# Row statistics moved from a pass over reloaded rows into the first stage, and three steps of the last stage moved

## The chip, the cores and the metric

The kernel runs on one core of one Trainium2 chip. The time is the device time of that core in microseconds (us), from one launch to its end. Times of single instructions, waits and busy shares come from one profiled execution, which took 5380.17 us as a whole, with a span of 5378.4 us from the first instruction to the last.

## The reference, cut to what matters

Two blocks follow each other, over 32 batches of a 128 x 1024 float32 matrix x and a context of the same shape.

```python
# block 1: attention over chunks of 64 columns of the context, 8 heads, projected
out = attention(ctx, ctx, ctx, W_in, b_in, W_out, b_out) * mask + x
mu  = mean(out, axis=2); var = mean(square(out - mu), axis=2)
y   = (out - mu) * rsqrt(var + 1e-5)          # statistics of each row of 1024
# block 2: p = first 3 rows of the context, K = 30 nearest columns of each column
idx = top_k(2 p.p - |p|^2 - |p'|^2, 30)
feat = spherical(p[idx] - p)                  # rho, theta, phi
h   = lrelu(bn(feat @ W1)); h = lrelu(bn(h @ W2)); h = lrelu(bn(h @ W3))
att = softmax(h, over the 30)                 # bn: over all batches, columns and ranks
return y + einsum(y[idx], att)
```

The batch normalisations need sums over all batches, so block 2 has two barriers over the whole input. Of block 1 only the row statistics (mean and variance of each of the 128 rows) matter for the change.

## The kernel before, in words

The kernel has three stages, and each engine runs its own program in order; semaphores tie them together.

**Stage A** (`stage_a`) goes over the 32 batches. In each, TensorE makes the distances of eight tiles of 128 columns, ScalarE moves them to SBUF (`pd_sb`), and VectorE searches each tile in four rounds of MAX8, FIND_INDEX8 and MATCH_REPLACE8 over 1024 values; tiles go in pairs t = 0, 2, 4, 6, with rounds r = 0 to 3. Into the same program go the attention (VectorE's maximum `largest`, ScalarE's exponentials, GpSimd's `normalise`), and the gathering of the neighbours' points of the batch before. VectorE writes the digits of the found indices (`digits`, L848 to L856) in the pairs t = 2 and t = 6, after round 2. GpSimd makes block 1's sum `y_s` (`rows`, L1103 and L1105): the first half of the columns in its tile 5, the second half in tile 1 of the next batch. SyncE then stores it to DRAM (`y_spill`). The stage ends with a tail that has the spherical coordinates.

**Stage B** (`stage_b`) makes the first two normalised layers over all batches: a long loop of 5 chunks of 1536 columns with TensorE products, ScalarE moves and VectorE leaky sums, then layer 3. Beside it, SyncE loads each batch's y back from DRAM, and ScalarE makes its row statistics: `row_total` (a pass with a running sum, L1332) and `row_spread` (the mean, and a pass of squares, L1337 and L1339), seven batches to a chunk.

**Stage E** (`stage_e`) goes over the batches again, in two halves q = 0 and 1 of 512 columns each; half number n is 2b + q. A half has eight groups g of 16 columns. For each group VectorE makes a one-hot tile (`oh`, L1846) in a ring of 4, TensorE multiplies it with the attention weights (`attend`, L1918), and ScalarE copies the result (`moved`, L1689). Between the groups TensorE multiplies the copied tiles of the half before with the transposed y (`gathered`, L1932), which is complete only behind group 7. Then VectorE may `add` the normalised y to that result (L1833), for which it waits on the semaphore `o_ready`. At the start of each half TensorE transposes the rows of the next half (`turn_pairs`, L1897), ScalarE copies them (L1674), and VectorE begins the next half's weights with them (`heat`, L1802). VectorE also carries the softmax of batch b + 2 in the half q = 1 (`soft`: at g = 2, 3, 6 and 7), whose exponential is ScalarE's (`exponent`, L1662), its last product and two digit cuts (L1773, L1739, L1740) in q = 0 at g = 0, and ScalarE the normalisation of y (`normalise`, L1651). The order is written out by hand in the `emit` function of each engine.

Of the kernel before, what the change touches and what calls it, by code (L numbers as in the profile page):

```python
# [15 lines left out]
ALU = mybir.AluOpType  # L16
# [8 lines left out]
P = 128  # L25
# [8 lines left out]
QUADS = 2  # L34
# [91 lines left out]
def build(nc, x, ctx, mask, w_in, b_in, w_out, b_out, w1, g1, b1, w2, g2, b2, w3, g3, b3, consts, out):  # L126
    y_dram = nc.dram_tensor("y_spill", [B, C, T], F32, kind="Internal").ap()
    with ExitStack() as whole:
        def held(name, shape, dt=F32):
            return whole.enter_context(nc.sbuf_tensor(name, shape, dt))  # L130

        cst = held("cst", [P, NCONST])
        con = {n: cst[:, a:b] for n, (a, b) in _at.items()}
        planes = held("planes", [P, 3, N])
        idx_all = held("idx_all", [P, N], U16)
        row_mean = held("row_mean", [P, B])
        row_dev = held("row_dev", [P, B])
        last_bn = held("last_bn", [P, 2])
        sums = held("sums", [P, 3, STRETCHES])
        wts = dict(w1b=held("w1b", [P, 6, 2, 3]), gb1=held("gb1", [P, 2, 6]), w2b=held("w2b", [P, 3, 6]),  # L140
                   gb2=held("gb2", [P, 2, 3]), w3b=held("w3b", [P, 3]), gb3=held("gb3", [P, 2]))
        weights = (w1, g1, b1, w2, g2, b2, w3, g3, b3)
        stage_a(nc, x, ctx, mask, w_in, b_in, w_out, b_out, consts, y_dram, cst, con, planes, idx_all,
                sums, wts, weights)
        stage_b(nc, con, planes, sums, last_bn, wts, y_dram, row_mean, row_dev)
        stage_e(nc, con, planes, idx_all, row_mean, row_dev, last_bn, y_dram, out)


def stage_a(nc, x, ctx, mask, w_in, b_in, w_out, b_out, consts, y_dram, cst, con, planes, idx_all, sums, wts, weights):
    OHR = 3  # L150
    XR = 97
    with ExitStack() as st:
# [48 lines left out]
        y_s = sb("y_s", [P, 2, HALF])  # L201

# [37 lines left out]
        y_ready = sem("y_ready")  # L240
        bits_ready = sem("bits_ready")
# [580 lines left out]
        def _(dve):  # L822
# [37 lines left out]

            def emit(b, j, par, first, last):
# [4 lines left out]
                for t in range(0, TILES, 2):  # L866
                    s = b * TILES + t
                    for r in range(RANKS):
# [23 lines left out]
                        if t == 2 and r == 2 and not first:  # L892
                            digits(b - 1, 1 - par, 1)
                        if t == 6 and r == 2:
                            digits(b, par, 0)

# [11 lines left out]
            digits(B - 1, 1, 1)  # L908

# [66 lines left out]
        def _(pool):  # L976
# [70 lines left out]
            def emit(b, j, par, first, last):  # L1047
                second = isinstance(b, int) and b == 1
                steps = Steps((b - 1) * GSTEPS - (0 if first or second else len(slot_groups[0]) * 4))
                for t in range(TILES):  # L1050
# [32 lines left out]
                    if t == 4 and not last:  # L1083
# [5 lines left out]
                        squares_split(b + 1, 1 - par, misc_base(b) + (12 if first else 16))  # L1089
            def normalise(s, t):  # L1090
# [60 lines left out]
            gather(B - 1, 1, 1, range(GROUPS), steps)  # L1151
            pool.wait_ge(g_done, B * NG)


def stage_b(nc, con, planes, sums, last_bn, wts, y_dram, row_mean, row_dev):
# [10 lines left out]
    YRING = 3  # L1166
    ROW_STEPS = 3
    with ExitStack() as st:
# [16 lines left out]
        with ExitStack() as s2:  # L1185
# [10 lines left out]
            y_s = sb2("y_back_s", [P, YRING, T])  # L1196
            row_sum = sb2("row_sum", [P, B])
# [13 lines left out]
            y_back = [sem2(f"c_y_back{i}") for i in range(YRING)]  # L1211
            row_step = sem2("c_row_step")
# [23 lines left out]

            @block.sync
            def _(sp):
                for b in range(B):
                    if b >= YRING:  # L1240
                        sp.wait_ge(row_step, (b - YRING) * ROW_STEPS + 4)
                    sp.dma_start(y_s[:, b % YRING, :], y_dram[b]).then_inc(y_back[b % YRING], 16)

# [46 lines left out]
            def _(act):  # L1290
# [21 lines left out]
                rows_behind = ((0, 1), (2,), (3,), (4, 5), (6,))  # L1312
                ROWS_PER = 7
# [15 lines left out]
                def row_total(b):  # L1329
                    act.wait_ge(y_back[b % YRING], (b // YRING + 1) * 16)  # L1330
                    rows = y_s[:, b % YRING, :]
                    a.activation(rows, rows, ACT.Identity, accum_out=row_sum[:, b:b + 1]).then_inc(row_step, 1)  # L1332

                def row_spread(b):
                    rows = y_s[:, b % YRING, :]
                    act.wait_ge(row_step, max(b * ROW_STEPS - 1, 1))
                    a.activation(row_mean[:, b:b + 1], row_sum[:, b:b + 1], ACT.Identity, scale=-1.0 / T).then_inc(row_step, 1)  # L1337
                    act.wait_ge(row_step, b * ROW_STEPS + (2 if b == B - 1 else 3))
                    a.activation(rows, rows, ACT.Square, bias=row_mean[:, b:b + 1], accum_out=row_dev[:, b:b + 1]).then_inc(row_step, 1)  # L1339

                def row_stats(b):
                    if b < B:
                        row_total(b)
                    if 0 < b <= B:
                        row_spread(b - 1)

                first(0)
                for c in range(NC):
                    for j in range(MADE):
                        move(c * MADE + j)  # L1350
                        for r in rows_behind[j]:
                            row_stats(c * ROWS_PER + r)
# [174 lines left out]
def stage_e(nc, con, planes, idx_all, row_mean, row_dev, last_bn, y_dram, out):  # L1527
# [5 lines left out]
    with ExitStack() as st:  # L1533
# [106 lines left out]
        def _(act):  # L1640
            a = nc.scalar
            act.wait_ge(ln_step, 1)
            a.activation(rstd[:], row_dev[:], ACT.Sqrt, scale=1.0 / T, bias=epsc[:]).then_inc(sd_ready, 1)
# [47 lines left out]
            def emit(b, j, par, last, further):  # L1691
                for q in range(QUADS):
# [4 lines left out]
                    for g in range(NGR):  # L1697
# [3 lines left out]
                        if g == 2 and q == QUADS - 1 and further:  # L1701
# [3 lines left out]
                        if g == 3 and q == QUADS - 1 and not last:  # L1705
# [16 lines left out]
        def _(dve):  # L1722
# [8 lines left out]
            v.tensor_tensor(nmr[:], row_mean[:], rstd[:], ALU.mult).then_inc(ln_step, 1)  # L1731
# [103 lines left out]
            def emit(b, j, par, last, further):  # L1835
                for q in range(QUADS):
                    n = b * QUADS + q
                    dve.wait_ge(pairs_ready, n + 1)
                    for g in range(NGR):
# [8 lines left out]
                        if g == 2 and passed(n - 1):  # L1848
# [133 lines left out]
```

## Time and profile before

| | before |
|---|---|
| three runs, median | 5377.02 us (5375.8 to 5380.17) |
| the profiled execution, whole and span | 5380.17 us, 5378.4 us |
| mean granted clock of TensorE | 0.904 of full |
| busy: TensorE, VectorE | 4301.0 us (80%), 5185.1 us (96%) |
| busy: ScalarE, GpSimd | 3928.0 us (73%), 2495.9 us (46%) |
| stage A with its tail, B, E (by VectorE's rows) | to 3885.6, to 4203.8, to 5378.4 us |
| loads of y in stage B | 32 of 512 KB |

A busy share says how long an engine was at work in the whole span, not that it set the time: a stage's pace is set by the engine that has no idle time in that stage, or by a wait that comes back in each round. In the page's slices VectorE stands at 9 tenths or more nearly throughout, and TensorE does so only in the last 8 of 40.

### The profile page before, as it was taken

To read this page: it belongs to the slowest core of one execution; us is meant where nothing else is said; L and a number is where in the kernel's file an instruction comes from. 1 tells how busy PE (TensorE), PEld (TensorE's weight loads), DVE (VectorE), ACT (ScalarE), POOL (GpSimd) and SP (SyncE) were. 2 spreads that over 40 slices of the span, in tenths; PEclk is the share of its full clock that TensorE was granted. 3 is DMA by queue.
4 is the path that set the end of the run, shared out by engine and by line. 5 is a ranking of instruction groups with operands and counts; after the bars stand their busy time and mean duration, and the time that the engine had idled before them with its cause. 6 is when DMAs were issued, how large, how long until landed. Compare 5 with 4: busy or idle time off the path is not lost. (4 is left out here: it accounts for less than half of the span.)

```text
span 5378.4 us, 152862 instructions
## 1 busy us (share of the span) xinstructions
PE 4301.0 (80%) x62610; PEld 2637.6 (49%) x63182; DVE 5185.1 (96%) x7564; ACT 3928.0 (73%) x9456; POOL 2495.9 (46%) x3012
## 2 busy tenths in 40 slices
PE   6777787777787877878778877784186699999999
PEld 2444444444444444444444444442032577777777
DVE  7999999999999999999999999998998999999998
ACT  3677777777777777777777777776476677777776
POOL 3566676666676666766767666664100000000000
PEclk7899999999999998989998989986598799999999
DMA  1001000010000000000100001000021001010100
GB/s 32 17 17 33 17 17 17 17 33 17 17 17 17 28 22 17 18 17 17 33 17 17 17 17 33 18 9 5 12 78 35 23 29 34 32 34 28 34 32 28
DMA packets 140072, 129.32 MB, mean 24 GB/s; under 512 B 105840, under 2 KB 106352, under 8 KB 139248
## 3 DMA queue, kind: packets, MB, share of 16 engines
q1 hardware_dynamic: 139376, 119.51, 7.4%
q8 instruction: 502, 8.22, 0.6%
q14 instruction: 194, 1.59, 0.1%
HBM read 85.93 MB, written 33.55 MB: 22 GB/s over the span
## 5 line engine op out<-in xcount | busy, mean ns | idle before, releaser
L878 DVE MAX8 vals<-pd_sb 128x8 f32<-128x1024 f32 x1024 | 1204.8, 1218 | 64.1 <-ACT pd_sb L590 64.1
L590 ACT ACTIVATE ohT<-oh_ps 128x512 bf16<-128x512 f32 x1920 | 1152.7, 615 | 154.0 <-PE oh_ps L484 130.0
L883 DVE FIND_INDEX8 idx<-vals,pd_sb 128x8 uint16<-128x1024 f32 x1024 | 1249.7, 1224 | 0.0
L505 PEld LDWEIGHTS g_ps<-tparts,ohT 128*128 128x128 bf16 x23040 | 860.7, 98 | 366.9 <-issue 124.5
L505 PE MATMUL g_ps<-tparts,ohT 128*128 128x24 bf16 x23040 | 875.8, 175 | 88.4 <-issue 34.5
L885 DVE MATCH_REPLACE8 pd_sb<-vals,pd_sb 128x1024 f32<-128x1024 f32 x768 | 933.3, 1215 | 0.0
L729 ACT ACTIVATE sS<-s_ps,mx 128x64 f32<-128x64 f32 x2048 | 608.9, 327 | 252.3 <-DVE mx L900 251.6
L1918 PEld LDWEIGHTS e_a_ps<-planes,e_oh 120*128 120x128 bf16 x24576 | 677.7, 97 | 223.0 <-issue 111.2
L484 PE MATMUL oh_ps<-bitsT,code 128*128 128x512 bf16 x1348 | 574.4, 430 | 214.0 <-ACT bitsT L747 126.9
L1689 ACT COPY e_at<-e_a_ps 128x512 f32<-128x512 f32 x512 | 548.4, 1071 | 255.7 <-PE e_a_ps L1918 251.6
L409 PE MATMUL pd_ps<-ctx_s 128*128 128x512 f32 x1024 | 635.1, 705 | 86.3 <-ACT pd_sb L590 84.2
L1918 PE MATMUL e_a_ps<-planes,e_oh 120*128 120x32 bf16 x24576 | 689.5, 177 | 13.7 <-DVE e_oh L1846 13.7
L1846 DVE TENSOR_TENSOR e_oh<-e_pairs,e_iotan 120x2048 bf16<-120x2048 bf16 x512 | 621.1, 1219 | 1.7 <-PE e_a_ps L1918 1.7
L1092 POOL TENSOR_TENSOR sS<-sS,rs 128x512 f32<-128x512 f32 x256 | 266.8, 1042 | 758.5 <-DVE rs L904 758.4
L1024 POOL TENSOR_TENSOR gsb<-gsb 128x240 f32<-128x240 f32 (+2 forms) x1152 | 554.7, 482 | 90.3
L1116 POOL TENSOR_TENSOR kz<-kt,cst 128x1024 f32<-128x1024 f32 x256 | 486.8, 1902 | 180.9 <-ACT kt L590 173.6
L484 PEld LDWEIGHTS oh_ps<-bitsT,code 128*128 128x128 bf16 x1920 | 189.1, 101 | 751.4 <-ACT ohT L590 299.2
L1932 PE MATMUL e_o_ps<-e_at,e_xT 128*128 128x512 f32 x1024 | 548.3, 628 | 0.2 <-ACT e_at L1689 0.2
L590 ACT ACTIVATE pd_sb<-pd_ps,nxx 128x512 f32<-128x512 f32 x512 | 365.2, 713 | 226.5 <-PE pd_ps L411 226.0
L1021 POOL TENSOR_TENSOR gsb<-gsb,hi1h 128x480 f32<-128x480 f32 x384 | 443.4, 1155 | 68.9 <-ACT gsb L671 68.9
L729 ACT ACTIVATION_READ_ACCUMULATOR sS<-s_ps,mx 128x1 f32 x2048 | 452.6, 221 | 0.0
L442 PE MATMUL s_ps<-xp,negs 32*64 32x512 bf16 x512 | 111.3, 431 | 390.7 <-ACT sS L729 387.8
(278 smaller groups left out, 6699.7 us busy)
## 6 DMA issues: line engine op xcount, KB each, us to landing
ctx_s<-in_ctx SPq DMA_DIRECT2D x32, 512.0 KB, 4.7
maskb<-in_mask_Bx1x_ff SPq DMA_DIRECT2D x32, 512.0 KB, 6.4
x_s<-in_x SPq DMA_DIRECT2D x32, 512.0 KB, 5.6
y_spill<-y_s SPq DMA_DIRECT2D x32, 512.0 KB, 3.0
y_back_s<-y_spill SPq DMA_DIRECT2D x32, 512.0 KB, 3.2
e_y<-y_spill SPq DMA_DIRECT2D x32, 512.0 KB, 3.7
out<-e_o SPq DMA_DIRECT2D x64, 256.0 KB, 2.4
table<-in_ctx SPq DMA_DIRECT2D x96, 4.0 KB, 5.8
```

What stands on the lines that cost most here:

```text
L409: nc.tensor.matmul(pd_ps[:], ctx_s[:, par, bass.ts(t, P)], ctx_s[:, par, bass.ts(h, HALF)], start=True, stop=False)
L484: nc.tensor.matmul(oh_ps[k % 2][:], code[:, k % KT, :], bitsT[:, k // KT, :], start=True, stop=True).then_inc(oh_ready, 1)
L505: m = nc.tensor.matmul(found_ps[gi % 2][:, k % GK, t, :], ohT[:, k % OHR, bass.ts(t, P)], tparts[:, par, part, :], start=(part == 0), stop ...
L590: return nc.scalar.activation(dst, src, func, scale=scale, bias=bias)
L729: m = nc.scalar.activation(sS[:, t % 2, hd, :], s_ps[:, hd, :], ACT.Exp, bias=mx[:, t % 2, hd:hd + 1], accum_out=rs[:, t % 2, hd:hd + 1])
L878: nc.vector.max(vals[:, i, :], pd_sb[:, (t + i) % RING, :]).then_inc(topk_step, 1)
L883: found = nc.vector.max_index(idx16[:, par, t + i, 8 * r:8 * r + 8], vals[:, i, :], work)
L885: nc.vector.match_replace(work, vals[:, i, :], work, REMOVED).then_inc(topk_step, 1)
L1024: steps(nc.gpsimd.tensor_tensor(sums[:, :, 0:width], sums[:, :, 0:width], sums[:, :, width:2 * width], ALU.add))
L1689: a.copy(dst, a_ps[g % 2][:]).then_inc(a_moved, 1)
L1846: v.tensor_tensor(oh[pp, g % RING], low.to_broadcast([QCOLS, NB // 2, LO, 2]), row.to_broadcast([QCOLS, NB // 2, LO, 2]), ALU.is_equal).th ...
L1918: m = nc.tensor.matmul(a_ps[g % 2][:, i].rearrange("p t e -> p (t e)"), oh[pp, g % RING, i // 2, :, i % 2], spr[q][pp, part, :, (g * NB + ...
```

## The change

It does three things.

1. The row statistics move to stage A. VectorE gets `row_stats(b, h)`: a BN_STATS over each half row of `y_s` as soon as it is complete, and behind the second half a BN_AGGR that gives mean and variance of the row. GpSimd copies the two numbers into `stats_all`, which replaces `row_mean` and `row_dev`. They stand behind the digits on VectorE, at t = 2 and t = 6, and behind tile 5's work on GpSimd.
2. Stage B loses the loads of y, the ring for them and ScalarE's row passes. Stage E takes the variance as it is, and makes the sign of the mean itself.
3. In stage E, `add` moves from g = 2 to g = 0 on VectorE; on ScalarE `exponent` moves from g = 2 to g = 5 and `normalise` from g = 3 to g = 2.

```diff
@@ stage_a, tiles and semaphores
+        bnst = sb("bnst", [P, 2, 6])
+        mv = sb("mv", [P, 2])
+        bn_step = sem("bn_step")
+        mv_ready = sem("mv_ready")
+        mv_kept = sem("mv_kept")
@@ stage_a, vector
+            def row_stats(b, h):
+                dve.wait_ge(y_ready, b * 2 + h + 1)
+                nc.vector.bn_stats(bnst[:, h, :], y_s[:, h, :]).then_inc(bn_step, 1)
+                if h == 1:
+                    if not (isinstance(b, int) and b == 0):
+                        dve.wait_ge(mv_kept, b)
+                    gate(dve, bn_step, b * 2 + 2, dve_gates)
+                    nc.vector.bn_aggr(mv[:], bnst[:].rearrange("p h s -> p (h s)")).then_inc(mv_ready, 1)
+
                         if t == 2 and r == 2 and not first:
                             digits(b - 1, 1 - par, 1)
+                            row_stats(b - 1, 1)
                         if t == 6 and r == 2:
                             digits(b, par, 0)
+                            row_stats(b, 0)
             digits(B - 1, 1, 1)
+            row_stats(B - 1, 1)
@@ stage_a, gpsimd
+                    if t == 5 and not first:
+                        gate(pool, mv_ready, b, pool_gates)
+                        nc.gpsimd.tensor_copy(stats_all[:, bass.ds(b - 1, 1), :].rearrange("p b s -> p (b s)"),
+                                              mv[:]).then_inc(mv_kept, 1)
+            pool.wait_ge(mv_ready, B)
+            nc.gpsimd.tensor_copy(stats_all[:, B - 1, :], mv[:]).then_inc(mv_kept, 1)
             pool.wait_ge(g_done, B * NG)
+            pool.wait_ge(mv_kept, B)
@@ stage_b, sync and scalar
-            @block.sync
-            def _(sp):
-                for b in range(B):
-                    if b >= YRING:
-                        sp.wait_ge(row_step, (b - YRING) * ROW_STEPS + 4)
-                    sp.dma_start(y_s[:, b % YRING, :], y_dram[b]).then_inc(y_back[b % YRING], 16)
-                def row_total(b):
-                    act.wait_ge(y_back[b % YRING], (b // YRING + 1) * 16)
-                    rows = y_s[:, b % YRING, :]
-                    a.activation(rows, rows, ACT.Identity, accum_out=row_sum[:, b:b + 1]).then_inc(row_step, 1)
...
                         move(c * MADE + j)
-                        for r in rows_behind[j]:
-                            row_stats(c * ROWS_PER + r)
@@ stage_e, scalar
-            a.activation(rstd[:], row_dev[:], ACT.Sqrt, scale=1.0 / T, bias=epsc[:]).then_inc(sd_ready, 1)
+            a.activation(rstd[:], stats_all[:, :, 1], ACT.Sqrt, bias=epsc[:]).then_inc(sd_ready, 1)
-                        if g == 2 and q == QUADS - 1 and further:
+                        if g == 5 and q == QUADS - 1 and further:
                             exponent(b + 2)
-                        if g == 3 and q == QUADS - 1 and not last:
+                        if g == 2 and q == QUADS - 1 and not last:
                             normalise(b + 1, j if par == 0 else j + 1, 1 - par)
@@ stage_e, vector
-            v.tensor_tensor(nmr[:], row_mean[:], rstd[:], ALU.mult).then_inc(ln_step, 1)
+            v.scalar_tensor_tensor(nmr[:], stats_all[:, :, 0], -1.0, rstd[:], ALU.mult, ALU.mult).then_inc(ln_step, 1)
-                        if g == 2 and passed(n - 1):
+                        if g == 0 and passed(n - 1):
                             add(n - 2, b - 1, q, 1 - par)
```

What stands in a row on VectorE at the start of a half q = 1 of stage E, before (`e_oh` is the one-hot, `e_hot` the heat, `e_o` the add, `e_z` the softmax of a later batch):

```order
L1846 TENSOR_TENSOR e_oh<-e_pairs,e_iotan 120x2048 x2
L1802 TENSOR_TENSOR e_hot<-e_pairs,e_hiio 120x1024
L1846 TENSOR_TENSOR e_oh<-e_pairs,e_iotan 120x2048
L1833 TENSOR_TENSOR e_o<-e_o_ps,e_x 128x512
L1759 SCALAR_TENSOR_TENSOR e_z<-e_z 128x240
```

And what stands there now:

```order
L1835 TENSOR_TENSOR e_oh<-e_pairs,e_iotan 120x2048
L1822 TENSOR_TENSOR e_o<-e_o_ps,e_x 128x512
L1835 TENSOR_TENSOR e_oh<-e_pairs,e_iotan 120x2048
L1791 TENSOR_TENSOR e_hot<-e_pairs,e_hiio 120x1024
L1835 TENSOR_TENSOR e_oh<-e_pairs,e_iotan 120x2048
L1748 SCALAR_TENSOR_TENSOR e_z<-e_z 128x240
```

The add stands behind the first one-hot of the half, ahead of the second, instead of behind the third. In a half q = 0 the piece behind it, now (the product of the attention `e_att` and the digit cuts `e_dig` follow the add, and the second one-hot follows them):

```order
L1835 TENSOR_TENSOR e_oh<-e_pairs,e_iotan 120x2048
L1822 TENSOR_TENSOR e_o<-e_o_ps,e_x 128x512
L1762 TENSOR_TENSOR e_att<-e_z,e_total 128x240
L1728 TENSOR_SCALAR e_dig<-idx_all 128x240
L1729 TENSOR_SCALAR e_dig<-idx_all 128x240
L1835 TENSOR_TENSOR e_oh<-e_pairs,e_iotan 120x2048
```

Before, the add stood behind the third one-hot there too; product and cuts have not moved. On VectorE in stage A, at t = 2, there stands now:

```order
L852 TENSOR_TENSOR bits<-idx,bitval 128x896
L856 TENSOR_SCALAR hi<-idx 128x4x30
L860 TENSOR_TENSOR hi1h<-hi,hival 128x960
L867 BN_STATS bnst<-y_s 128x6
L872 BN_AGGR mv<-bnst 128x2
L891 MAX vals<-pd_sb 128x8 x2
```

Before, the two maxima followed the digits directly.

## Rows read from the trace of the kernel before

**Rows 1.** busy time by stage: stretch, length, busy us (x instructions), clock, DMA, GB/s
```profile
0.00:3667.90 3667.90, 2867.86 (x35073) 1644.41 (x35632) 3590.86 (x5321) 2708.21 (x8087) 2431.39 (x2936) 0.90 0.07 20
...
4203.80:5378.40 1174.60, 1151.52 (x26176) 857.60 (x26176) 1103.35 (x1830) 896.88 (x962) 0.00 (x0) 0.98 0.10 32
```

**Rows 2.** who VectorE waited for in stage A; columns: us in total, times, longest
```profile
DVE vals L878 <- ACT pd_sb L590: 64.1, 27, 21.7
```

**Rows 3.** busy time by stage, of stage B's long loop
```profile
3921.60:4138.10 216.50, 184.14 (x414) 80.44 (x414) 214.97 (x147) 141.85 (x215) 0.00 (x0) 0.92 0.20 71
```

**Rows 4.** VectorE in order of time, end of stage B; columns: start, duration, instruction
```profile
4161.90 1.88 DVE L1520 BATCH_NORM_STATS2 bst<-planes 128x6 f32<-128x512 f32 x3
...
4199.10 0.56 DVE L1490 BATCH_NORM_AGGREGATE sm_mv<-bst 128x2 f32<-128x90 f32 x1
```

**Rows 5.** GpSimd's second addition and VectorE's digits, one batch
```profile
2049.61 1.27 POOL L1105 TENSOR_TENSOR y_s<-y_s,x_s 128x512 f32<-128x512 f32 x1
...
2070.59 1.14 DVE L848 TENSOR_TENSOR bits<-idx,bitval 128x896 uint16<-128x896 uint16 x1
```

**Rows 6.** VectorE in the tail of stage A, with and without GpSimd working
```profile
3702.67 1.14 DVE L920 TENSOR_SCALAR x_s<-planes 128x960 f32<-128x960 int32 x1
...
3723.49 0.65 DVE L920 TENSOR_SCALAR pd_sb<-planes 128x960 f32<-128x960 int32 x1
```

**Rows 7.** instructions grouped by line, ScalarE in stage B; busy us, mean ns, idle
```profile
L1339 ACT ACTIVATE y_back_s<-y_back_s,row_mean 128x1024 f32<-128x1024 f32 x32 | 36.8, 1149 | 1.0
```

**Rows 8.** TensorE in order of time, half q=1 of stage E
```profile
4739.56 1.10 PE L1932 MATMUL e_o_ps<-e_at,e_xT 128*128 128x512 f32 x2
4740.51 0.44 PE L1897 MATMUL e_pr_ps<-e_identb,e_rowsb 128*120 128x128 bf16 x5
4740.78 2.57 PE L1918 MATMUL e_a_ps<-planes,e_oh 120*128 120x32 bf16 x96
4743.20 1.96 PE L1932 MATMUL e_o_ps<-e_at,e_xT 128*128 128x512 f32 x4
...
4758.80 0.44 PE L1897 MATMUL e_pr_ps<-e_identb,e_rowsb 128*120 128x128 bf16 x5
```

**Rows 9.** output multiplies and add at the end of stage E
```profile
5366.21 1.10 PE L1932 MATMUL e_o_ps<-e_at,e_xT 128*128 128x512 f32 x2
...
5367.35 0.69 DVE L1833 TENSOR_TENSOR e_o<-e_o_ps,e_x 128x512 f32<-128x512 f32 x1 [8.34 <-PE e_o_ps L1932]
```

**Rows 10.** VectorE in order of time, half q=1 of stage E
```profile
4738.66 2.36 DVE L1846 TENSOR_TENSOR e_oh<-e_pairs,e_iotan 120x2048 bf16<-120x2048 bf16 x2
4741.71 0.69 DVE L1802 TENSOR_TENSOR e_hot<-e_pairs,e_hiio 120x1024 bf16<-120x1024 bf16 x1 [0.69 <-ACT e_pairs L1674]
...
4743.46 0.68 DVE L1833 TENSOR_TENSOR e_o<-e_o_ps,e_x 128x512 f32<-128x512 f32 x1
4744.06 0.40 DVE L1759 SCALAR_TENSOR_TENSOR e_z<-e_z 128x240 f32<-128x240 f32 x1
...
4753.23 0.58 DVE L1767 TENSOR_REDUCE e_total<-e_z 128x8 f32<-128x240 f32 x1
...
4754.52 1.21 DVE L1846 TENSOR_TENSOR e_oh<-e_pairs,e_iotan 120x2048 bf16<-120x2048 bf16 x1
```

**Rows 11.** VectorE in order of time, half q=0 of stage E
```profile
4721.78 0.41 DVE L1773 TENSOR_TENSOR e_att<-e_z,e_total 128x240 f32<-128x240 f32 x1
...
4722.36 1.23 DVE L1846 TENSOR_TENSOR e_oh<-e_pairs,e_iotan 120x2048 bf16<-120x2048 bf16 x1
```

**Rows 12.** ScalarE in order of time, half q=1 of stage E
```profile
4747.25 0.41 ACT L1662 ACTIVATE e_z<-e_z 128x240 f32<-128x240 f32 x1
...
4753.49 1.08 ACT L1689 COPY e_at<-e_a_ps 128x512 f32<-128x512 f32 x1
```

**Rows 13.** TensorE in stage B, after standing idle and later
```profile
4150.80 2.05 PE L1281 MATMUL made_ps<-planes,bend 128*128 128x512 f32 x2 [4.69 <-ACT sq_out L1371]
...
4156.20 1.02 PE L1281 MATMUL made_ps<-planes,bend 128*128 128x512 f32 x2
```

More of the change, by code:

```diff
@@ L135, in build @@
         idx_all = held("idx_all", [P, N], U16)
-        row_mean = held("row_mean", [P, B])
-        row_dev = held("row_dev", [P, B])
+        stats_all = held("stats_all", [P, B, 2])
         last_bn = held("last_bn", [P, 2])
@@ L142, in build, with stage_a @@
         weights = (w1, g1, b1, w2, g2, b2, w3, g3, b3)
-        stage_a(nc, x, ctx, mask, w_in, b_in, w_out, b_out, consts, y_dram, cst, con, planes, idx_all,
+        stage_a(nc, x, ctx, mask, w_in, b_in, w_out, b_out, consts, y_dram, cst, con, planes, idx_all, stats_all,
                 sums, wts, weights)
-        stage_b(nc, con, planes, sums, last_bn, wts, y_dram, row_mean, row_dev)
-        stage_e(nc, con, planes, idx_all, row_mean, row_dev, last_bn, y_dram, out)
-def stage_a(nc, x, ctx, mask, w_in, b_in, w_out, b_out, consts, y_dram, cst, con, planes, idx_all, sums, wts, weights):
+        stage_b(nc, con, planes, sums, last_bn, wts)
+        stage_e(nc, con, planes, idx_all, stats_all, last_bn, y_dram, out)
+def stage_a(nc, x, ctx, mask, w_in, b_in, w_out, b_out, consts, y_dram, cst, con, planes, idx_all, stats_all, sums, wts, weights):
     OHR = 3
@@ L1151, in _, with stage_b @@
             gather(B - 1, 1, 1, range(GROUPS), steps)
+            pool.wait_ge(mv_ready, B)
+            nc.gpsimd.tensor_copy(stats_all[:, B - 1, :], mv[:]).then_inc(mv_kept, 1)
             pool.wait_ge(g_done, B * NG)
-def stage_b(nc, con, planes, sums, last_bn, wts, y_dram, row_mean, row_dev):
+            pool.wait_ge(mv_kept, B)
+def stage_b(nc, con, planes, sums, last_bn, wts):
     C1, C2 = 6, 3
@@ L1165, in stage_b @@
     T_PER = 6 + MADE * (C2 + 1)
-    YRING = 3
-    ROW_STEPS = 3
     with ExitStack() as st:
@@ L1195, in stage_b @@
             diag = sb2("diag", [P, MADE, 3, P])
-            y_s = sb2("y_back_s", [P, YRING, T])
-            row_sum = sb2("row_sum", [P, B])
             bend3 = sb2("bend3", [P, 2, P])
@@ L1210, in stage_b @@
             sum_ready = sem2("c_sum_ready")
-            y_back = [sem2(f"c_y_back{i}") for i in range(YRING)]
-            row_step = sem2("c_row_step")
             diag_ready = sem2("c_diag_ready")
@@ L1311, in _ @@
                 act.wait_ge(bn_ready, 1)
-                rows_behind = ((0, 1), (2,), (3,), (4, 5), (6,))
-                ROWS_PER = 7
                 def first(c):
@@ L1327, in moments @@
                                      accum_out=hsq[:, i, c:c + 1]).then_inc(moment, 1)
-                def row_total(b):
-                    act.wait_ge(y_back[b % YRING], (b // YRING + 1) * 16)
-                    rows = y_s[:, b % YRING, :]
-                    a.activation(rows, rows, ACT.Identity, accum_out=row_sum[:, b:b + 1]).then_inc(row_step, 1)
[L1334 to L1345, printed above, removed]
                 first(0)
@@ L1524, in _, with stage_e @@
                 dve.wait_ge(bn_ready, 3)
-def stage_e(nc, con, planes, idx_all, row_mean, row_dev, last_bn, y_dram, out):
+def stage_e(nc, con, planes, idx_all, stats_all, last_bn, y_dram, out):
     NB = 16
```

## The prediction, made blind

> **What bounds the kernel now.** I read the times and the page's busy shares first, then the busy time by stage, then the waits and rows of one engine in each stage. Stage A (0 to 3668 us) is VectorE's: it is busy 3590.86 of 3667.90 us, TensorE 2867.86, GpSimd 2431.39 [rows 1]. The only wait that recurs on it is the first search of a tile for its distances, 64.1 us in 27 waits, the longest 21.7 [rows 2]; the other 26 are 1.6 us each, in a batch of some 114 us (3668/32). Stage B's long loop is VectorE's as well: 214.97 of 216.50 us, with ScalarE at 141.85 [rows 3]. Stage E (4204 to 5378 us) is TensorE's: 1151.52 of 1174.60 us, but VectorE is close behind with 1103.35 [rows 1]. In stage E, I call S the start of a half's first TensorE instruction, the transposes of the next pairs; a batch has two halves, q=0 and q=1.
>
> **Stage A: the row statistics.** The change puts 64 BN_STATS of 128x512 and 32 BN_AGGR on VectorE there. Three BN_STATS of that shape took 1.88 us, 0.63 each, and one BN_AGGR over 90 numbers 0.56 [rows 4]. 64 x 0.63 = 40.3 us. The new BN_AGGR has 12 numbers and must wait until the BN_STATS just ahead of it has been written: from 0.07 us, if the 0.56 were all per number, to 0.56 and a small wait, say 0.7. I take 0.25: 32 x 0.25 = 8. Together 48 us, with ends 40 and 63. All of it is on the path: behind the new instructions the searches of the next round are queued, and VectorE has next to no idle time there to give. Its one recurring wait, for distances, comes at the start of a pair of tiles, and the chain behind it (ScalarE's exponentials, TensorE's product) begins at VectorE's own maximum in the pair before; of the four pairs of a batch the statistics stand in the two that have the digits in that chain's time already, so I let none of the wait absorb them.
>
> The added wait for the finished rows costs nothing as long as GpSimd's second addition comes before the digits on VectorE. It ended at 2050.9, the digits began at 2070.6 [rows 5]: 19.7 us of cover. If that were gone, the searches, and with them everything, would wait. GpSimd's 32 copies of two numbers per partition come behind its work of tile 5 with a third of the stage idle, so nothing for them. SyncE's queue gets nothing in stage A. Only the 64th BN_STATS and the last BN_AGGR lie in the tail; I leave them in the sum.
>
> BN_STATS was seen while GpSimd slept, and in stage A GpSimd works two thirds of the time. Next to GpSimd a TENSOR_SCALAR of 128x960 took 1.14 us, with GpSimd quiet 0.65 [rows 6], so a neighbour can slow a VectorE instruction. The Trainium skill, page "SBUF — State Buffer", section "Who interferes with whom", says that a VectorE instruction with at most one SBUF input and outside the two-port modes does not contend with GpSimd, and that tensor_scalar can enter such a mode. By that rule BN_STATS, with one input, stays at its price; by the TENSOR_SCALAR row it would pay too. The rows alone bound it: 0.63 us for 512 numbers is 1.2 ns a number, the pace of the slow TENSOR_SCALAR (1.14/960), not of the fast one (0.65/960 = 0.7). There was no fast mode to lose, so I keep 0.63; the contended price is a rival below.
>
> **Stage B: the passes removed.** 32 loads of y and, on ScalarE, 32 x 5 instructions go, two of the five over whole rows; one such group was 36.8 us [rows 7], so some 74 us for the two. They lie beside VectorE, which had 1.5 us idle in 216.5, all at the loop's start [rows 3]. Nothing: what would be late next is what is late already. The loads were on SyncE's queue, which nothing else in stage B uses. The changed expressions for the deviation and the mean are single instructions for single instructions: nothing.
>
> **Stage E: three moves.** The addition of the finished half (to be called add) goes from behind the third one-hot of a half to behind the first. It waits for the last output multiplies of the half before, which start at 4739.56, 0.95 us ahead of S = 4740.51 [rows 8]. At the end of the kernel an add started 1.14 us after such a pair's start (5366.21 to 5367.35) [rows 9]. So it can start at S + 0.19. Before the change VectorE never meets this wait: it issues two one-hots from 4738.66, waits for the pairs until 4741.71, and adds at 4743.46 [rows 10].
>
> Half q=1, after the change: add from S+0.20, next instruction S+0.80 (4743.46 to 4744.06 is 0.60 [rows 10]), one-hot 1 from there, 1.23 long [rows 11], seen by TensorE at about S+2.08 (0.05 for the signal). TensorE begins group 0 at S+0.27 and has two groups in 2.42 us (4740.78 to 4743.20 [rows 8]), so it wants one-hot 1 at S+1.48. It stands still 0.60 us. The heat of the next half follows at S+1.93 without its 0.69 of waiting, and VectorE gets to the place behind one-hot 2 at S+3.68 instead of 3.55 (heat to the end of one-hot 2 is 4741.71 to 4743.46, 1.75 [rows 10]): that wait was only exchanged. VectorE is 0.13 later, TensorE 0.60, so VectorE catches nothing up and loses nothing.
>
> Half q=0: behind the add come the attention's product and two digit cuts before one-hot 1, 0.58 us (4721.78 to 4722.36 [rows 11]). One-hot 1 is then ready at S+2.66, a stand of 1.18 us. I take 1.1, as TensorE may regain a little where it waits for VectorE today.
>
> The exponential moves from behind the copy of group 2 to behind that of group 5, in half q=1. Its reader on VectorE, the sum over ranks, stood at 4753.23, S+12.72 [rows 10], and would now be reached at S+12.85. ScalarE copied group 5 at 4753.49, S+12.98, for 1.08, and the exponential took 0.41 [rows 12]; with TensorE 0.60 later group 5 is ready at the same S+12.95. So the sum starts at S+14.25, VectorE waits 1.4. From the sum to the next one-hot was 1.29 (4753.23 to 4754.52 [rows 10]): the last one-hot is ready at S+16.8. TensorE's half took 18.29 (4740.51 to 4758.80 [rows 8]), its last group starts some 2.16 before the end (1.21 + 0.95), now at S+16.73. A stand of 0.1 us, 0 to 1. The normalisation moves one group ahead; it waits for adds that come earlier too, and the copies are not late for TensorE: nothing.
>
> There are 31 halves of each kind with an add: 31 x (0.60 + 0.10 + 1.1) = 56 us. Ends: the wait 0.3 shorter per half gives 37; TensorE restarting 0.3 later gives 75.
>
> **The sum.** 48 + 0 + 56 = 104 us. Against the profiled execution's own 5380.17 that is 5484; it was the slowest of three, 3.2 above the median of 5377.02, so 5481.
>
> **Rivals.** First, the moves in stage E are free (TensorE has work enough to pass over the late one-hot): 5377 + 48 = 5425. For it speaks that VectorE's wait of 0.69 is only exchanged; against it that TensorE must take the groups in order and has one group, 1.21 us, between S and its need. 0.13.
>
> Second, the side below: ScalarE, not VectorE, sets the pace of stage B, and the 74 us of passes come off the end. It ends below before from the point where stage E costs less than 26 us; with stage E free it gives 5377 + 48 - 74 = 5351. VectorE's 1.5 us idle in that loop speak against it. 0.03.
>
> Third, TensorE's clock: stage E ran at a granted clock of 0.98, stage A, where TensorE is busy 78%, at 0.90 [rows 1]. After 4.69 us idle a pair of f32 multiplies took 2.05 us, the same pair later 1.02 [rows 13], the two levels of 1.2 and 2.4 GHz. If one group in ten of 62 x 8 fell to the lower level, at 0.95 more each, 47 us come on top: 5528. The Trainium skill, page "TensorE: Matmul & The Clock Gate", section "What's actually happening", has the clock set by how busy TensorE was recently; by that rule new stands in stage E could bring it down. 0.09.
>
> Fourth, BN_STATS shares a port with GpSimd after all: 0.49 more (1.14 - 0.65 [rows 6]), up to twice that, in two thirds of 64: 21 to 41 us on top, about 5512. 0.07.
>
> **Numbers.** The forecast holds 0.68; its own range, from 40 + 37 to 63 + 75, is 5454 to 5515. Reaching to the first and third rivals gives 5424 to 5524. What a measurement of this kernel can tell from no change is about 0.2%, 11 us: slower 0.95, within it 0.02, faster 0.03.
>
> **What would show it.** Stage A's end 48 us later and its BN_STATS at 0.63 with no wait for y; stage B's loop again 216 us, with ScalarE idle more; in stage E the adds with a wait for the output multiplies, TensorE standing ahead of group 1 by 0.6 and 1.2 in turn, each batch 1.8 us longer. I am wrong if VectorE waits for GpSimd in stage A, if stage B's loop is under 210 us, if batches in stage E are as long as before, or if the granted clock there is under 0.95.

## The result, and the profile after

The changed kernel takes 5468.99 us (5462.51 to 5471.75, four runs) where the kernel before, run beside it, takes 5376.41: 1.0171 times as long, 95% interval 1.0153 to 1.0188, or 92.6 us more. Forecast were 104 more, 5481. The profiled execution took 5458.58 us and its span is 5456.7.

Where it went, by VectorE's rows (the tail of stage A ends at 3911.8 instead of 3885.6, stage B at 4229.7 instead of 4203.8):

| | forecast | the two profiles | each part alone, timed |
|---|---|---|---|
| stage A with its tail | +48 | +26.2 | +38.9, B with it |
| stage B | 0 | -0.3 | no_rows_b: +2 |
| stage E | +56 | +52.4 | +51.1 |
| all | +104 | +78.3 | +90.0 (measured together +92.6) |

The two profiles lie closer together than the medians: the profiled run of before was the longest of its four, and that of after shorter than each of its four. In the traces of the six kernels whose stage A is that of before, this stage ends between 3872.2 and 3885.6 us. Of those 13.4 us 11.4 are VectorE's wait for distances (52.7 to 64.1 us in total), and the trace of before is the longest in both. The right-hand column, from experiments below, is the one to go by.

Busy time by stage, after; columns as in [rows 1]. The first two lines answer to [rows 1], the third to [rows 3]:

```profile
0.00:3694.00 3694.00, 2853.61 (x35096) 1636.36 (x35654) 3635.36 (x5415) 2721.90 (x8088) 2436.50 (x2968) 0.91 0.07 20
4229.70:5456.70 1227.00, 1159.38 (x26176) 864.00 (x26176) 1106.54 (x1830) 902.30 (x962) 0.00 (x0) 0.99 0.09 30
...
3947.80:4164.20 216.40, 183.59 (x414) 80.44 (x414) 214.94 (x146) 66.43 (x53) 0.00 (x0) 0.92 0.00 0
```

In stage A VectorE stays the busiest engine. Stage B's loop takes the same 216.4 us with ScalarE's 141.85 us of work down to 66.43. In stage E TensorE has 8 us more busy time in 52 more of length: the other 44 it stands idle.

The groups of VectorE's new instructions in stage A (columns: line, engine, shape, count | busy us, mean ns | idle before), and who was waited for, after (us in total, times, longest), which answers to [rows 2] in its first line:

```profile
L867 DVE BATCH_NORM_STATS2 bnst<-y_s 128x6 f32<-128x512 f32 x63 | 43.2, 686 | 0.0
L872 DVE BATCH_NORM_AGGREGATE mv<-bnst 128x2 f32<-128x12 f32 x31 | 6.5, 209 | 4.5 <-issue 0.5
```

```profile
DVE vals L891 <- ACT pd_sb L594: 42.1, 28, 21.7
...
ACT e_at L1678 <- PE e_a_ps L1907: 295.7, 414, 3.0
DVE e_o L1822 <- PE e_o_ps L1921: 73.9, 64, 8.3
PE e_a_ps L1907 <- DVE e_oh L1835: 58.7, 70, 9.3
DVE e_total L1756 <- ACT e_z L1651: 39.2, 32, 1.3
```

BN_STATS has no idle time before it, so it never waits for the finished rows. All 64 of them overlap an instruction of GpSimd, 62 its cast `bitsb<-bits`. The wait for distances is 42.1 us where this trace of before had 64.1, and the other five with its stage A 52.7 to 62.3. The add now waits (73.9 us in 64 times, 8.3 of it at the kernel's end as before), the sum over ranks waits 1.3 a batch, and TensorE's wait for one-hots is 58.7 where the kernel before had 13.7. The 45 us more are that idle time. The same waits in stage E before:

```profile
DVE e_hot L1802 <- ACT e_pairs L1674: 48.1, 62, 3.5
DVE e_o L1833 <- PE e_o_ps L1932: 14.9, 2, 8.3
PE e_a_ps L1918 <- DVE e_oh L1846: 13.7, 8, 9.3
```

Stage A, one round with the second half's statistics, VectorE after:

```profile
1913.49 0.23 DVE L919 RECIPROCAL rs<-rs 128x8 f32<-128x8 f32 x1
1913.60 0.68 DVE L915 TENSOR_REDUCE mx<-s_ps 128x8 f32<-128x512 f32 x1
1914.16 1.16 DVE L852 TENSOR_TENSOR bits<-idx,bitval 128x896 uint16<-128x896 uint16 x1
1915.25 0.29 DVE L856 TENSOR_SCALAR hi<-idx 128x120 uint16<-128x120 uint16 x1
1915.57 0.66 DVE L860 TENSOR_TENSOR hi1h<-hi,hival 128x960 bf16<-128x960 uint16 x1
1916.14 0.69 DVE L867 BATCH_NORM_STATS2 bnst<-y_s 128x6 f32<-128x512 f32 x1
1916.96 0.21 DVE L872 BATCH_NORM_AGGREGATE mv<-bnst 128x2 f32<-128x12 f32 x1
1917.10 2.35 DVE L891 MAX8 vals<-pd_sb 128x8 f32<-128x1024 f32 x2
```

From BN_STATS to the next search is 0.96 us; the first half's, without BN_AGGR, takes 0.60 to its MAX8 (1859.49 to 1860.09 in the same batch). 32 x (0.60 + 0.96) = 50 us of work, against 48 in the sum.

Stage E, the half q=0 after. TensorE first, with its turns at 4846.37 and (next half, q=1) 4864.97, then VectorE; they answer to [rows 8, 10, 11]:

```profile
4846.37 0.44 PE L1886 MATMUL e_pr_ps<-e_identb,e_rowsb 128*120 128x128 bf16 x5
4846.65 1.36 PE L1907 MATMUL e_a_ps<-planes,e_oh 120*128 120x32 bf16 x48
4849.03 1.37 PE L1907 MATMUL e_a_ps<-planes,e_oh 120*128 120x32 bf16 x48 [1.02 <-DVE e_oh L1835]
...
4864.97 0.44 PE L1886 MATMUL e_pr_ps<-e_identb,e_rowsb 128*120 128x128 bf16 x5
4865.25 1.36 PE L1907 MATMUL e_a_ps<-planes,e_oh 120*128 120x32 bf16 x48
4867.05 1.12 PE L1907 MATMUL e_a_ps<-planes,e_oh 120*128 120x32 bf16 x38 [0.44 <-DVE e_oh L1835]
```

```profile
4846.57 0.69 DVE L1822 TENSOR_TENSOR e_o<-e_o_ps,e_x 128x512 f32<-128x512 f32 x1 [0.43 <-PE e_o_ps L1921]
...
4847.75 1.22 DVE L1835 TENSOR_TENSOR e_oh<-e_pairs,e_iotan 120x2048 bf16<-120x2048 bf16 x1
...
4865.17 0.69 DVE L1822 TENSOR_TENSOR e_o<-e_o_ps,e_x 128x512 f32<-128x512 f32 x1 [1.33 <-PE e_o_ps L1921]
4865.78 1.22 DVE L1835 TENSOR_TENSOR e_oh<-e_pairs,e_iotan 120x2048 bf16<-120x2048 bf16 x1
```

The add starts 0.20 us behind the turn (the first transposes of the half), as worked out, and TensorE stands 1.02 and 0.44 us in turn ahead of its second group (forecast 1.1 and 0.60).

### The profile page after: what moved, and what is told of

Its sections match the earlier page's. It is cut to its first block and busy times, and to the rows that moved or that the text cites. A ratio compares the mean times of both kernels' runs of the same rounds, so it can differ in the third digit from the quotient of the medians.

```text
span 5456.7 us, 152862 instructions
## 1 busy us (share of the span) xinstructions
PE 4292.5 (79%) x62610; PEld 2634.9 (48%) x63182; DVE 5235.3 (96%) x7660; ACT 3871.1 (71%) x9296; POOL 2502.9 (46%) x3044
## 5 line engine op out<-in xcount | busy, mean ns | idle before, releaser
L891 DVE MAX8 vals<-pd_sb 128x8 f32<-128x1024 f32 x1024 | 1209.2, 1227 | 42.3 <-ACT pd_sb L594 42.1
L1907 PE MATMUL e_a_ps<-planes,e_oh 120*128 120x32 bf16 x24576 | 699.7, 177 | 58.7 <-DVE e_oh L1835 58.7
L413 PE MATMUL pd_ps<-ctx_s 128*128 128x512 f32 x1024 | 616.7, 686 | 88.4 <-ACT pd_sb L594 86.5
```

The source lines that it names most:

```text
L413: nc.tensor.matmul(pd_ps[:], ctx_s[:, par, bass.ts(t, P)], ctx_s[:, par, bass.ts(h, HALF)], start=True, stop=False)
L891: nc.vector.max(vals[:, i, :], pd_sb[:, (t + i) % RING, :]).then_inc(topk_step, 1)
L1907: m = nc.tensor.matmul(a_ps[g % 2][:, i].rearrange("p t e -> p (t e)"), oh[pp, g % RING, i // 2, :, i % 2], spr[q][pp, part, :, (g * NB + ...
```

## The experiments

Each time is the median of 4 to 11 runs, taken beside runs of the kernel before, which took 5371 to 5374 us in the median. "Statistics alone" below is the run stats_a_alone.

| run | us | ratio to before, 95% |
|---|---|---|
| stats_a_alone | 5411.48 | 1.0070 (1.0056 to 1.0084) |
| order_e_alone | 5423.65 | 1.0094 (1.0078 to 1.0109) |
| add_alone | 5428.5 | 1.0104 (1.0088 to 1.0119) |
| exp_alone | 5394.32 | 1.0039 (1.0025 to 1.0053) |
| stats_before_max | 5440.69 | 1.0122 (1.0105 to 1.0139) |
| double_stats | 5426.44 | 1.0095 (1.0078 to 1.0112) |
| no_rows_b | 5375.67 | 1.0001 (0.9991 to 1.001) |
| max_ahead_2 | 5322.77 | 0.9903 (0.9887 to 0.992) |
| max_ahead_2_stats | 5372.99 | 1.0001 (0.9992 to 1.001) |
| max_ahead_all | 5307.4 | 0.9879 (0.9864 to 0.9894) |
| add_at_1 | 5366.0 | 0.9991 (0.9982 to 1.0) |
| ahead_all_add_1 | 5304.22 | 0.9874 (0.9858 to 0.9889) |

### The parts one by one

**stats_a_alone**, the changed kernel with

```diff
-                        if g == 5 and q == QUADS - 1 and further:
+                        if g == 2 and q == QUADS - 1 and further:
                             exponent(b + 2)
-                        if g == 2 and q == QUADS - 1 and not last:
+                        if g == 3 and q == QUADS - 1 and not last:
                             normalise(b + 1, j if par == 0 else j + 1, 1 - par)
-                        if g == 0 and passed(n - 1):
+                        if g == 2 and passed(n - 1):
                             add(n - 2, b - 1, q, 1 - par)
```

> The row statistics as changed (64 BN_STATS and 32 BN_AGGR on VectorE in stage A, the passes and loads of stage B gone), but stage E in its order of before: add behind one-hot 3, exponential behind the copy of group 2, normalisation behind group 3. Theory 1 (sum of two parts, with part of stage A's new work inside a wait that was there): the two profiles differ by 26 us in stage A and nothing in stage B, so this stands 25 to 40 us above the kernel before, and 52 to 56 below the changed one. Theory 2 (forecast as written, nothing absorbed): 48 above. Theory 3 (most of the loss is stage A's, and stage E's 52 us hangs on it in some way): over 60 above.

38.9 us above before: within theory 1's range and under the 48 of theory 2. It is 57.5 under the changed kernel, a little more than the 52 to 56 expected, and 53.7 if each is held against the runs of before beside it. Stage E took 1175.3 us in its profile (4235.3 to 5410.6), as before.

**order_e_alone**, the kernel before with the same three lines turned the other way.

> The kernel before with only the three moves of stage E. Theory 1: 50 to 56 us above the kernel before, stages A and B to the microsecond as they were; adds wait for the output multiplies, TensorE stands ahead of group 1 by some 0.4 and 1.0 us. Together with the run of the statistics alone it adds up to the whole difference of 93 within 10. Rival (the two parts interact): the sum is off by over 15 us.

51.1 above. With the 38.9 it makes 90.0, against 92.6 for both together: no interaction of the two parts can be told.

**add_alone** (before, with `g == 0` for the add) and **exp_alone** (before, with `g == 5` for the exponential).

> The kernel before with one edit: the add goes from behind one-hot 3 to behind one-hot 1. Theory 1: the add carries nearly all of stage E's cost, 31 x (0.60 + 1.1), less what the trace showed smaller: 45 to 54 us above the kernel before, TensorE's stand ahead of group 1 as in the changed kernel. Rival: add and exponential share the cost, half each, some 26 us.

> The kernel before with one edit: the exponential goes from behind the copy of group 2 to behind that of group 5. VectorE will wait for it, 1.2 to 1.5 us in 30 batches. Theory 1: VectorE has this much in hand by the end of a half (TensorE holds it back through the ring of one-hots), so the end moves by 0 to 5 us. Rival: the wait goes through to TensorE, 30 x 1.3 = 39 us.

The add alone costs 56 us, 2 above the range expected and 5 more than all three moves together. In the profiles stage E takes 1228.8 us with the add alone and 1229.4 with the three moves, so there they cost the same; the 5 us of the medians are not explained. The exponential alone costs 21.8: neither free nor the whole 39. Who waited in stage E, add_alone:

```profile
DVE e_o L1833 <- PE e_o_ps L1932: 116.2, 64, 8.3
...
PE e_a_ps L1918 <- DVE e_oh L1846: 58.7, 70, 9.3
```

order_e_alone:

```profile
DVE e_o L1833 <- PE e_o_ps L1932: 75.8, 64, 8.3
PE e_a_ps L1918 <- DVE e_oh L1846: 58.7, 70, 9.3
DVE e_total L1767 <- ACT e_z L1662: 39.3, 32, 1.3
```

and exp_alone:

```profile
DVE e_total L1767 <- ACT e_z L1662: 45.0, 32, 1.8
...
PE e_a_ps L1918 <- DVE e_oh L1846: 30.4, 38, 9.3
...
DVE e_hot L1802 <- ACT e_pairs L1674: 25.9, 32, 3.5
```

TensorE's own wait is the same 58.7 with and without the exponential's move: VectorE's 39.3 us of waiting for the exponential come off its 116.2 of waiting for the output multiplies. The one wait is exchanged for the other. With the add in its old place there is only the heat's wait for the pairs to exchange it for, 48.1 us in the kernel before, 25.9 with the exponential late. That takes 22 of the new 44 us (45.0 less the 0.9 that were there before) and the other 22 reach the end, measured 21.8; TensorE's wait for one-hots goes from 13.7 to 30.4.

### Stage B

**no_rows_b**: before without `row_stats(...)` in ScalarE's loop and without SyncE's loads of y. It leaves the row statistics out altogether, so its result is not the reference's.

> The kernel before without the row statistics altogether: stage B's 32 loads and 160 ScalarE instructions are gone, nothing is added in stage A, and stage E takes a mean of 0 and a variance of 1 for every row (set by two memsets), so its output is not the reference's. Theory 1: the passes lay beside VectorE, so the time is that of the kernel before within 3 us and stage B's loop takes 216 us again. Rival: the passes cost something in stage B, and up to 74 us go.

2 us above before, inside the interval of no difference. 74 us of ScalarE's work were worth nothing.

### What absorbs part of the statistics

The statistics put 50 us of instructions on VectorE and cost 39. These are VectorE's rows for the wait for distances, with the maximum over the scores (TENSOR_REDUCE) of the second pair's third round, the third maximum back from it. Before:

```profile
1560.38 0.65 DVE L900 TENSOR_REDUCE mx<-s_ps 128x8 f32<-128x512 f32 x1
...
1597.28 1.23 DVE L878 MAX8 vals<-pd_sb 128x8 f32<-128x1024 f32 x1 [1.47 <-ACT pd_sb L590]
```

After:

```profile
541.45 0.66 DVE L915 TENSOR_REDUCE mx<-s_ps 128x8 f32<-128x512 f32 x1
...
578.45 1.23 DVE L891 MAX8 vals<-pd_sb 128x8 f32<-128x1024 f32 x1 [0.59 <-ACT pd_sb L594]
```

The two lie 36.90 and 37.00 us apart, though in the second pair of numbers 0.96 us of statistics stand between them, and the wait is 0.88 shorter. Over all batches that wait (25 before, 26 after) the median distance is 36.89 and 37.00, the mean wait 1.49 and 0.58. The distance alone does not show where the chain begins, since VectorE has next to no other idle time between the two: it is VectorE's own work there, 35.4 us before and 36.4 after, and the wait. The releases show it. Followed back from the waiting search, from each engine to the instruction that released it (ScalarE's copy of the distances, TensorE's product and so on in turn), the chain ends at this maximum for all 25 waits before and all 26 after. So this maximum starts a chain of ScalarE and TensorE, and what VectorE does behind the maximum can come off the wait at the chain's end.

The chain is not of one length: 35.9 to 38.0 us from batch to batch before, and 36.5 to 37.0 in the mean of each of the six traces with the old stage A. With the statistics it is 37.0 (after) and 37.1 (stats_a_alone). So part of what stands behind the maximum is absorbed, and part is not since the chain got longer too.

**stats_before_max**: statistics alone, with

```diff
                             inverse(s + r // 2 - 1, t + r // 2 - 1)
+                            if t == 2 and r == 2 and not first:
+                                row_stats(b - 1, 1)
                             largest(s + r // 2, t + r // 2)
                         if t == 2 and r == 2 and not first:
                             digits(b - 1, 1 - par, 1)
-                            row_stats(b - 1, 1)
```

> The run of the statistics alone, with one of its two places changed: the statistics of the second half (BN_STATS and BN_AGGR, some 1.4 us a batch) stand ahead of the maximum over the scores in the round in question and no longer behind it and behind the digits. Theory 1: the recurring wait for distances ends a chain that begins at that maximum, so what stands behind the maximum is partly absorbed by the wait and what stands ahead of it is not: the wait goes back from about 23 us in all (first wait of 21.7 left out) to 31 to 42 as before the change, and the time is 10 to 20 us above the statistics alone (5411), at 5421 to 5431. Theory 2 (the wait is that of ScalarE and TensorE among themselves, wherever VectorE puts 1.4 us): the same time as the statistics alone within 5 us.

5440.7: 67 us above before and 29 above the statistics alone, where theory 1 expected 10 to 20; theory 2 (no change) falls. Its rows:

```profile
1242.26 0.64 DVE L916 TENSOR_REDUCE mx<-s_ps 128x8 f32<-128x512 f32 x1
...
1279.50 1.23 DVE L891 MAX8 vals<-pd_sb 128x8 f32<-128x1024 f32 x1 [2.33 <-ACT pd_sb L594]
```

```profile
DVE vals L891 <- ACT pd_sb L594: 94.9, 32, 21.7
```

```profile
L852 DVE TENSOR_TENSOR bits<-idx,bitval x64: 612/1123/1366, 143.7 to 3745.7; 128x896 uint16<-128x896 uint16 x64
```

The distance is 37.24 (median 37.23), but the wait grew to 73 us (94.9 less the first of 21.7), past the 31 to 42 expected. The last line (min/median/max of the durations in ns) gives one reason: the bitwise AND of the digits, which stands inside the chain's time, fell from 1.14 us to 0.61 in the second pair. That is 31 x 0.53 = 16 us less work and as much more waiting. Against the statistics alone (its wait 47.0 less 21.7 is 25.3) the account closes: 73.2 - 25.3 - 16.4 = 31 us of wait come back, which is the 31 x 0.96 = 30 moved ahead of the maximum, and 29 us were measured. Against the kernel before it does not: 73.2 - 16.4 = 57 is still above 31 to 42. The chain is 37.2 us long in the mean here too, longer than in the old stage A, and more batches wait (30, where the six traces have 23 to 25). What makes it longer with the statistics in the kernel is not shown.

**double_stats**: statistics alone, with a second `bn_stats` into a tile of its own ahead of each.

> The run of the statistics alone with every BN_STATS of stage A issued twice, the extra one into a tile of its own that nothing reads. Theory 1 (an instruction queued on VectorE costs its pitch, 0.60 us): 64 x 0.60 = 38 us more, less up to 15 that what is left of the recurring wait still absorbs: 23 to 38 above the statistics alone. Rival (BN_STATS contends with GpSimd): pitches of 0.9 us or more and over 50 us more.

15 us above the statistics alone, under the 23 to 38 of theory 1 and far under the rival's 50. In its trace the added instructions cost 0.57 us each between two maxima (15.85 instead of 15.28), 64 x 0.57 = 36; the wait fell from 47.0 to 28.4, which takes 19 of it off. I had counted what was left of the wait at 15 where it was 25. BN_STATS took 0.676 and 0.686 in the mean there, each beside a working GpSimd, and 0.678 (median) in stage B, where GpSimd rests: no contention.

**max_ahead_2**: before, with the second pair's maximum 2.4 us earlier:

```diff
+                        ahead = t == 2 and r == 2
+                        if ahead:
+                            inverse(s + r // 2 - 1, t + r // 2 - 1)
+                            largest(s + r // 2, t + r // 2)
                         for i in range(2):
                             work = pd_sb[:, (t + i) % RING, :]
...
-                        if r % 2 == 0:
+                        if r % 2 == 0 and not ahead:
```

> The kernel before with one edit in stage A: in the third round of the second pair of tiles of each batch, the reciprocal and the maximum over the next tile's scores come between the two value searches and the two index searches, 2.4 us earlier, and no longer behind the index searches. Theory 1: that maximum begins the chain behind the recurring wait for distances, so the wait (31 to 42 us in all, the first of 21.7 left out) shrinks below 10 and the time falls by 20 to 40 us, to 5333 to 5353. Theory 2 (the chain's pace is ScalarE's and TensorE's, whatever VectorE does): the wait stays and the time is the same within 3 us.

5322.8, 51 us under before: more than the upper end of theory 1, and the wait is gone but for two:

```profile
DVE vals L878 <- ACT pd_sb L590: 27.0, 2, 21.7
```

```profile
L848 DVE TENSOR_TENSOR bits<-idx,bitval x64: 604/1122/1367, 143.2 to 3627.8; 128x896 uint16<-128x896 uint16 x64
```

64.1 - 27.0 = 37 us of waiting are gone (26 to 37, by the six traces with the old stage A), and again 31 x 0.52 = 16 of the AND; 51 less 16 makes 35.

**max_ahead_2_stats**: the same edit on top of the statistics alone.

> The row statistics as changed (stage E in its order of before), together with the maximum taken 2.4 us earlier in the second pair of tiles, which alone took the recurring wait away (5323). Theory 1: the wait is what absorbed part of the statistics; with no wait left, they cost their whole pitch, 32 x (0.60 + 0.96) = 50 us: 5368 to 5376, so 45 to 53 us over the run with the earlier maximum alone, where the statistics cost 39 beside the wait. Theory 2 (the statistics cost 39 wherever they stand): 5362 or less.

5373.0, 50.2 above max_ahead_2. With no wait to absorb them the statistics cost all of their 50 us; beside the wait they cost 39.

### The AND beside GpSimd, and a kernel faster than both

Where the AND takes 1.14 us, before (GpSimd and VectorE, one round):

```profile
2013.27 0.20 DVE L904 RECIPROCAL rs<-rs 128x8 f32<-128x8 f32 x1
2013.55 1.04 POOL L1092 TENSOR_TENSOR sS<-sS,rs 128x512 f32<-128x512 f32 x1 [2.78 <-DVE rs L904]
2013.93 1.14 DVE L848 TENSOR_TENSOR bits<-idx,bitval 128x896 uint16<-128x896 uint16 x1
```

and where it takes 0.62, max_ahead_2:

```profile
2095.32 1.04 POOL L1096 TENSOR_TENSOR sS<-sS,rs 128x512 f32<-128x512 f32 x1
2097.56 0.62 DVE L848 TENSOR_TENSOR bits<-idx,bitval 128x896 uint16<-128x896 uint16 x1
```

GpSimd waits for the reciprocal and multiplies right behind it, from 2013.55 to 2014.59; the AND is issued in that time and ends 0.48 after it. With the multiply over, it takes 0.62. That holds throughout: before, 63 of the 64 ANDs start during this multiply and the last during another GpSimd instruction, and they end 0.48 us after it in the median, whether they take 1.14 or, the last, 1.37; those that start beside no GpSimd instruction, 30 in max_ahead_2, take 0.60 to 0.62. The Trainium skill, page "SBUF — State Buffer", section "Who interferes with whom", has a VectorE instruction with two SBUF inputs contend with a GpSimd instruction that reads SBUF, over a pair of ports that it calls an exclusive lock. The rows agree nearly: an AND blocked in full until 2014.59 and 0.62 long from there would end at 2015.21, and it ended at 2015.07.

**max_ahead_all**: `ahead = r == 2`, all four pairs.

> The kernel before, with reciprocal and maximum ahead of the index searches in the third round of all four pairs of a batch. Theory 1 (the bitwise AND of the digits, 128x896 uint16, takes 1.14 us beside GpSimd's multiply, which starts at the reciprocal, and 0.61 away from it): the AND of the other half drops to 0.61 as well, 32 x 0.53 = 17 us less than with the second pair alone, 5302 to 5312. Rival (the AND's time has another cause, or the earlier maxima meet a wait for the scores): 5318 to 5335.

5307.4, as theory 1 has it, 15.4 under max_ahead_2. The AND's durations, and the wait:

```profile
L848 DVE TENSOR_TENSOR bits<-idx,bitval x64: 606/616/1365, 143.1 to 3612.2; 128x896 uint16<-128x896 uint16 x64
```

```profile
DVE vals L878 <- ACT pd_sb L590: 27.0, 2, 21.7
```

**add_at_1** (before, `g == 1` for the add) and **ahead_all_add_1** (with max_ahead_all).

> The kernel before with the add behind the second one-hot of a half (before: the third; in the change: the first). VectorE then reaches it at about S+0.5 and its multiplies are done at S+0.2, and behind it stands the heat, which today waits 0.7 for the pairs. Theory 1 (the cost of the change is that the add stands ahead of a one-hot that TensorE needs, while its multiplies still run): no cost, 0 to 12 us below the kernel before. Rival (an early add costs by what it displaces in order): half of the 56, over 20 us above.

> Both edits together: the maximum ahead of the index searches in all four pairs, and the add behind the second one-hot. They lie in different stages, so their effects should add: 5295 to 5312, under both kernels.

5366.0 and 5304.2. The add one one-hot later than in the change costs nothing: by the medians it is 5 us under before, with an interval that reaches 1.0, and 3 under max_ahead_all. The profiles say the same: stage E takes 1169.9 us in both, against 1173.9 to 1175.3 in the traces of all kernels with its old order. The heat's wait for the pairs, 48.1 us before, is what the add now fills:

```profile
DVE e_hot L1802 <- ACT e_pairs L1674: 26.7, 62, 1.6
```

The last run is the fastest kernel of this study, 1.3% under before, 3% under the changed one. It has nothing of the change: the statistics stay in stage B, and the add stands behind the second one-hot, a place that neither kernel has.

## Why the prediction came out as it did

- **What bounds each stage** held: VectorE in stage A, VectorE in stage B's loop (216.4 us with 75 us less on ScalarE), TensorE with VectorE close behind in stage E.
- **Stage A, the work**: 50 us against 48. BN_STATS has a pitch (from its start to the next instruction's) of 0.60 us (taken 0.63); BN_AGGR with its small wait adds 0.36 (taken 0.25, ends 0.07 and 0.7). By these terms the lower end of the work is 40.3 + 2.2 = 42.5, not 40.
- **Stage A, the wait**: here a step failed. "I let none of the wait absorb them" rested on a chain that begins at the maximum in the pair before. It begins one pair earlier, at the maximum behind which digits and statistics are queued: the releases lead back to it in every wait, and moving it 2.4 us ahead took the wait away. That the digits stood there already was no reason: what counts is what is added. The same statistics cost 50.2 us without the wait and 38.9 beside it, so 11 us are absorbed. Not all of the second half's 0.96 us comes off, as the chain is also longer with the statistics, for a reason that is not shown. The cost alone is 39 where the sum had 48.
- **Wait for the finished rows**: none, no idle time before any BN_STATS. GpSimd's 32 copies add no wait on VectorE, and the tail is as long as before: stage A's loop ends 26.1 us later and the tail 26.2.
- **BN_STATS beside GpSimd**: 0.66 to 0.69 long, pitch 0.60, also doubled. The fourth rival is out. This agrees with the rule that the prediction takes from the Trainium skill, page "SBUF — State Buffer", section "Who interferes with whom".
- **Stage B**: nothing, as forecast; the removal alone is within 0.1%. The second rival is out.
- **Stage E, the add**: mechanism and place were right, the stands 1.02 and 0.44 instead of 1.1 and 0.60; alone 56 us against 31 x 1.7 = 53.
- **Stage E, the exponential**: VectorE's wait of 1.3 was forecast at 1.4, its price at 0.1 a batch. Beside the moved add it costs nothing (5423.65 with it and the normalisation moved, 5428.5 without). Alone it would have cost 22 us, which the working did not see since it never took the two apart.
- **Stage E, the clock**: granted 0.99, not under 0.95. The third rival is out, and so is the first (moves free). The wider range that was to reach the third rival's 5528 ended at 5524.

By the parts run alone, stage A came out 9 us smaller (11 absorbed, 2 more of work) and stage E 5; together they would leave 90, and 92.6 were measured. The 2.6 between are within what the medians can tell.

The two parts came out below the sum, and the measured time lies in the range. For stages B and E the mechanism was the forecast one. For the wait in stage A it was not; that wait was merely too small, 11 us absorbed, to take the time out of the range.

What stays open is what in the chain of some 37 us sets its length: ScalarE and TensorE alternate in it, no run shortened it, and it differs from batch to batch and between the two stages A. The residual waits of some 0.5 us a batch after the change end at the same maximum as those before.

## What to carry to other kernels

A recurring wait of the bound engine is a budget: find the instruction of that engine which starts the chain behind it, by following back who released whom, and test it by moving that instruction. Here work put behind it was absorbed in part (11 of 50 us), 30 us of the same work moved ahead of it cost 29 more, and the instruction itself moved forward bought nearly the whole wait back, some 35 us for a reordering, and 16 more by what it did to the AND. A wait that varies from run to run must be read from several traces: one pair of them gave 26 us for a stage that cost 39. Before an instruction is moved ahead of one that the bound engine needs, ask when its own input is ready: the add cost 56 us behind the first one-hot, and none behind the second.

## What the runs showed of the hardware

- VectorE's AND over 128x896 uint16, two inputs in SBUF: 0.61 us alone, 1.14 when issued during GpSimd's f32 multiply, and then it ends 0.48 after that one's end. The order of VectorE's own instructions decided which, by when it released GpSimd, and that was worth 16 us for each of the two places in a batch.
- BN_STATS over 128x512 f32: 0.66 to 0.69 us, the next instruction 0.60 after its start; in the median 0.69 beside a working GpSimd and 0.68 without. BN_AGGR over 12 numbers: 0.21 us, starting 0.82 after the BN_STATS that it waits for, with the next search 0.14 behind it.
